# LSTM over 128 steps on one core: first chunk of x ahead of the weights, zero products before the projections, Wh's last quarter in two halves

## The chip, the cores and the metric

The kernel runs on one core of one Trainium2 chip. The metric is the device time of one execution in microseconds; three executions of the kernel before had a median of 704.18 us (703.56 to 704.55). Engines are named as in the profile: PE multiplies (PEld loads its stationary operand), DVE and ACT work element by element, POOL reduces over partitions, SP and ACT issue the DMAs (as SPq and ACTq).

## The reference

```
x = x + lstm(x, h0, Wx, Wh, b)        # x: 32 x 128 x 512, h0: 32 x 512, Wx, Wh: 512 x 2048
xW = einsum('ntd,dg->ntg', x, Wx) + b
for t in range(128):
    a = xW[t] + h @ Wh
    i, f, o = sigmoid(a[:, :512]), sigmoid(a[:, 512:1024]), sigmoid(a[:, 1024:1536])
    g = tanh(a[:, 1536:])
    c = f * c + i * g                  # c starts at 0, h at h0
    h = o * tanh(c)
    out[t] = x[t] + h
```

Each step needs the h of the step before, so the 128 steps are a chain.

## The kernel before

**Layout.** The batch of 32 and four blocks j of hidden units fill the 128 partitions of the gates: a step's gates are one PSUM bank of 128 x 512 (`gates[:, s % PB, :]`, PB = 4 banks in turn). One logical product `x[t] @ Wx` is 4 row quarters m of the contraction times 4 column blocks j; the four j stand beside each other in the array and run together. In the steady state both weights are split into a high and a low half precision part, and a step is 48 products with Wx (`product`, `x_product`) done ahead of time and 48 with Wh (`recurrent`).

**The start.** In the first steps the split weights are not there yet, so the kernel works in full precision on the raw weights. `x_full` forms the x part of steps 0 to 3 from chunk 0 of x (four steps; turned by DVE into `x_first`) and `wx_raw`: 4 quarters m, 4 steps, 4 blocks j. An f32 product stands in the trace as two records, so these are 128 records. `h_full_product` forms the recurrent part of step 0 from h0 and `wh_raw`, quarter by quarter, each behind a wait for its 1 MB transfer (`wh_in[m]`). Steps 1 to 7 use `first_recurrent`, also on `wh_raw`. `warm_in(n)` is n rounds of four products with zeros that fill the time in which PE would stand idle; in the program before, three rounds stand ahead of the last quarter of Wh and ten behind it, while ACT and DVE work out h of step 0.

**What PE waits for at the start.** `open_bank` clears the four banks with products of zeros. Four products spread the bias over bank PB; ACT copies it into the four banks (`seeded`) and keeps it in `bias_units`. `x_full` waits for the seeds, for `x_turned` and for each quarter of Wx.

**The queues.** SP issues, in this order: Wx quarters 0 and 1, chunk 1 of x (four transfers of 64 KB, one for each j), Wx quarter 2, h0 (4), Wx quarter 3, the four quarters of Wh; then chunks 2 and 3 of x behind waits for `x_turned`, and the residual rows `x_res` (8). ACT issues the bias and the four transfers of chunk 0 of x. Both kinds of rows are read from the same memory; a row of x is 512 bytes, a row of a weight quarter 8 KB.

**Work beside it.** ACT and DVE find the largest element of Wx, from it a scale, and cut each of the eight halves q of Wx into a high part (`weight_hi`, ACT) and a low part (`weight_lo`, DVE). Low parts 6 and 7 stand in `first_jobs(0)`, that is behind DVE's work of step 0. `first_product(4)`, whose products stand between steps 1 and 2 on PE, waits for all of them.

Of the kernel before, what the change touches and what calls it, by code (L numbers as in the profile page):

```python
# [11 lines left out]
P = 128  # L12
# [7 lines left out]
RAW = BODY  # L20
PARTS = 2
WARM_START = 3
MAX_SEED_EXP = 60
# [13 lines left out]
def lstm_kernel(nc: bass.Bass, x: bass.AP, h0: bass.AP, wx: bass.AP, wh: bass.AP, bias: bass.AP,  # L37
# [21 lines left out]
    with ctx:  # L59
# [57 lines left out]

        gates = ctx.enter_context(nc.psum_tensor("gates", [P, PB + 1, GC], F32))

        wx_in = [sem(f"wx_in{m}") for m in range(M)]  # L120
        wh_in = [sem(f"wh_in{m}") for m in range(M)]
        h0_loaded = sem("h0_loaded")
# [80 lines left out]
        def _(sp):  # L203
# [23 lines left out]
            for n in range(2):  # L227
                sp.sem_inc(out_stored[n], OUT_FREE)
            for m in range(M):
                sp.dma_start(wx_raw[:, m, :], wx_rows[m, :, :]).then_inc(wx_in[m], 16)  # L230
                if m == 1:
                    load_x(0, 1)
                if m == 2:
                    for j in range(J):
                        sp.dma_start(h0_in[Q * j:Q * j + Q, :], h0_rows[j, :, :]).then_inc(h0_loaded, 16)
            for m in range(M):
                sp.dma_start(wh_raw[:, m, :], wh_rows[m, :, :]).then_inc(wh_in[m], 16)
            sp.wait_ge(x_turned, 1)
            load_x(0, 2)
# [41 lines left out]
        def _(act):  # L281
# [36 lines left out]
            def step(i, s):  # L318
# [14 lines left out]
                for f in range(PARTS):  # L333
                    act.wait_ge(c_ready, PARTS * now + f + 1)
                    act.activation(of_blocks(tc[:, u, :], f), of_units(c[:, u, :], f), ACT.Tanh)\  # L335
                       .then_inc(tc_ready, 1)
                seed(i, s + PB)
                if known(i) and now < 2:
                    weight_sum(wh_raw, wh_part, now, 0, G * H, wh_max[:, now:now + 1], wh_sums_ready)
# [11 lines left out]

            act.dma_start(bias_row[:, :], bias_rows).then_inc(bias_loaded, 16)
            for j in range(J):
                act.dma_start(x_raw[Q * j:Q * j + Q, 0, :, :], x_units[0, j, :, :, :])\  # L354
                   .then_inc(x_raw_loaded[0], 16)
            act.wait_ge(spare_ready, 1)
            act.activation(spare[:, 2:3], spare[:, 0:1], ACT.Sigmoid)
# [10 lines left out]
            act.wait_ge(wx_scale_ready, 1)  # L368
            for q in range(2 * M):
                weight_hi(wx_raw, wx_part, wx_scale, q, wx_hi_ready)  # L370
                if q == 1:
                    first_hi()
# [15 lines left out]
        def _(dve):  # L388
# [107 lines left out]
            def first_jobs(s):  # L496
                if s == 0:
                    for q in (6, 7):
                        weight_lo(wx_raw, wx_part, wx_scale, q, wx_hi_ready, wx_lo_ready)
                if s == 1:  # L500
                    step_scales(0, 1)
                    x_max_of(0, 2)
                    x_turn_of(0, 2)
                    weight_top(wh_raw, 3, 0, HALF, wh_max[:, 3:4])
                if s == 2:
                    wh_scale_of()
                if s == 3:
                    floor_of()
                    x_scales(0, 2)
                    wh_pieces(0)  # L510
                    x_turn_of(0, 3)
                if s == 4:
                    x_lo(0, 2, 0)
                    wh_pieces(1, 2)
                if s == 5:
                    step_scales(0, 2)
                    x_scales(0, 3)
                    wh_pieces(3, 4)
                if s == 6:
                    x_lo(0, 2, 1)  # L520
                    x_max_of(0, 4)
                    wh_pieces(5, 6)
                if s == 7:
                    x_turn_of(0, 4)
# [100 lines left out]
            x_scales(0, 1)  # L625
            for q in range(6):
                weight_lo(wx_raw, wx_part, wx_scale, q, wx_hi_ready, wx_lo_ready)
# [13 lines left out]
        def _(pe):  # L641
# [21 lines left out]
            def h_full_product(s, m):  # L663
                for j in range(J):
                    last = nc.tensor.matmul(  # L665
                        gates[Q * j:Q * j + Q, s % PB, :], hT_full[:, s % 2, m, :],
                        raw_block(wh_raw, m, j), start=False, stop=m == M - 1, skip_group_check=True)
                return last

# [59 lines left out]
            def warm_in(count):  # L729
                for r in range(count):  # L730
                    for j in range(J):
                        nc.tensor.matmul(gates[Q * j:Q * j + Q, PB, :], zeros[:, 0:Q], zeros[:, :],
                                         start=False, stop=False, skip_group_check=True)

            pe.wait_ge(zeros_ready, 1)
            for n in range(PB):
                open_bank(n).then_inc(opened, 1)
            pe.wait_ge(ones_ready, 1)
            pe.wait_ge(bias_loaded, 16)
            for j in range(J):  # L740
# [3 lines left out]
                    start=True, stop=True, skip_group_check=True)  # L744
            last.then_inc(bias_spread, 1)
            pe.wait_ge(seeded, PB)
            pe.wait_ge(x_turned, 1)
# [5 lines left out]
            pe.wait_ge(hT_hi_ready, PARTS)  # L753
            for m in range(M):
                pe.wait_ge(wh_in[m], 16)
                last = h_full_product(0, m)
                if m == M - 2:
                    pe.wait_ge(bias_kept, 1)
                    warm_in(WARM_START)
            last.then_inc(gates_done, 1)  # L760
# [48 lines left out]
```

## Time and profile before

| | |
|---|---|
| median of 3 executions | 704.18 us |
| the profiled execution | 703.4 us |
| its span, first to last instruction | 701.3 us |
| mean granted TensorE clock | 0.999 |

The profiled execution took 2.1 us beyond its span. Times in rows are microseconds from the span's start; "mean ns of one" and durations in the rows by line are nanoseconds. A granted clock of 1.00 stands for full speed in the profile's windows even where products take twice as long; the durations of like products tell the two levels (1.2 and 2.4 GHz) apart.

### The profile page before, as it was taken

What the parts mean: (1) busy time and instruction counts of PE and PEld (TensorE: products, weight loads), DVE (VectorE), ACT (ScalarE), POOL (GpSimd) and SP (SyncE); (2) the same over time, 40 slices, a digit from 0 to 9 for tenths busy, and PEclk for the clock granted to TensorE, in tenths of its full rate; (3) what the DMA queues carried; (4) which work ended last, traced back from release to release, by engine and by line L of the source; (5) the groups of instructions that cost most, each with busy time, mean ns of one, the idle gap of its engine ahead of it and who ended that gap; (6) DMA issues with size and microseconds to landing.
All of it is one profiled execution on the core that took longest, in us unless ns stands there. A gap on an engine that the chain in (4) does not pass through costs nothing.

```text
span 701.3 us, 30245 instructions
## 1 busy us (share of the span) xinstructions
PE 687.3 (98%) x12240; PEld 322.7 (46%) x12240; DVE 503.5 (72%) x1865; ACT 325.6 (46%) x860; POOL 13.5 (2%) x40
## 2 busy tenths in 40 slices
PE   5999999999999999999999999999999999999996
PEld 1333444444444444444444444444444444444443
DVE  4788877777767777777777777777777777777664
ACT  5767535444444444443544444444444344454442
POOL 0000000000000000000000000000000000000000
PEclk9999999999999999999999999999999999999999
DMA  9701110111111011111011111101111101111100
GB/s 336 239 18 46 49 41 23 27 45 45 45 45 27 23 39 45 45 45 36 24 30 45 45 45 45 26 23 41 45 45 45 36 23 30 45 30 30 30 16 16
DMA packets 56724, 33.89 MB, mean 48 GB/s; under 512 B 6401, under 2 KB 55681, under 8 KB 55681
## 3 DMA queue, kind: packets, MB, share of 16 engines
q1 hardware_dynamic: 56032, 33.35, 17.1%
q10 hardware_dynamic: 674, 0.30, 0.2%
q8 instruction: 11, 0.18, 0.1%
q14 instruction: 7, 0.06, 0.0%
HBM read 25.24 MB, written 8.39 MB: 48 GB/s over the span
## 4 chain that ended last, share of the span: by engine, by line
PE 94%; DVE 3%; DMA 1%; ACT 1%; ACTq 0%; issue 0%; DVEq 0%
PE gates L644 45%; PE gates L651 44%; PE gates L665 3%; PE gates L658 2%; DMA x_raw<-in_x_dram 1%; DVE wh_part L412 1%; ACT tc L335 0%; ACT if_act L326 0%; DVE fc L534 0%; DVE ig L536 0%; DVE c L540 0%; ACTq L354 0%; DVE h_full L548 0%; DVE hT_full L552 0%; DVE out_buf L578 0%
## 5 line engine op out<-in xcount | busy, mean ns | idle before, releaser
L644 PE MATMUL gates<-wx_part,x_part 128*32 128x512 f16 x5952 | 342.7, 379 | 0.0
L651 PE MATMUL gates<-wh_part,hT 128*32 128x512 f16 x5760 | 332.0, 379 | 0.7 <-DVE hT L560 0.4
L644 PEld LDWEIGHTS gates<-wx_part,x_part 128*32 128x32 f16 x5952 | 160.1, 97 | 164.0 <-issue 4.3
L651 PEld LDWEIGHTS gates<-wh_part,hT 128*32 128x32 f16 x5760 | 146.0, 97 | 166.9 <-DVE hT L560 36.1
L326 ACT ACTIVATE if_act<-gates,unscale 128x256 f32<-128x256 f32 x128 | 60.6, 473 | 332.7 <-PE gates L651 318.1
L534 DVE TENSOR_TENSOR fc<-if_act,c 128x128 f32<-128x128 f32 x128 | 37.4, 292 | 126.6 <-ACT if_act L326 126.5
L556 DVE SCALAR_TENSOR_TENSOR h_part<-tc,h_scale,o_act 128x64 f16<-128x64 f32 x240 | 63.9, 266 | 30.3 <-ACT tc L335 30.1
L315 ACT ACTIVATE gates<-bias_units,seed_scale 128x512 f32<-128x512 f32 x124 | 83.2, 671 | 0.0
L335 ACT ACTIVATE tc<-c 128x64 f32<-128x64 f32 x256 | 60.0, 309 | 30.4 <-DVE c L540 30.4
L560 DVE STREAM_TRANSPOSE hT<-h_part 128x64 f16<-128x64 f16 x240 | 58.9, 245 | 8.3
L330 ACT ACTIVATE o_act<-gates,unscale 128x128 f32<-128x128 f32 x128 | 62.9, 492 | 0.0
L540 DVE TENSOR_TENSOR c<-fc,ig 128x64 f32<-128x64 f32 x256 | 46.5, 223 | 4.4
L328 ACT ACTIVATE g_act<-gates,unscale 128x128 f32<-128x128 f32 x128 | 46.0, 359 | 0.0
L567 DVE SCALAR_TENSOR_TENSOR h_part<-h,h_scale,h_part 128x128 f16<-128x128 f32 x120 | 42.3, 352 | 4.2
L578 DVE TENSOR_TENSOR out_buf<-h,x_res 128x128 f32<-128x128 f32 x128 | 43.7, 342 | 0.3
L571 DVE STREAM_TRANSPOSE hT<-h_part 128x128 f16<-128x128 f16 x120 | 37.4, 312 | 4.1
L536 DVE TENSOR_TENSOR ig<-if_act,g_act 128x128 f32<-128x128 f32 x128 | 37.4, 292 | 0.0
L428 DVE STREAM_TRANSPOSE x_turn<-x_raw 128x512 f32<-128x512 f32 x31 | 35.1, 1131 | 0.0
L563 DVE TENSOR_TENSOR h<-tc,o_act 128x128 f32<-128x128 f32 x128 | 32.1, 250 | 0.5 <-ACT tc L335 0.5
L303 ACT ACTIVATE x_part<-x_turn,x_scale 128x256 f16<-128x256 f32 x60 | 29.6, 493 | 0.2 <-issue 0.2
L665 PE MATMUL gates<-wh_raw,hT_full 128*32 128x512 f32 x256 | 29.2, 594 | 0.2 <-DVE hT_full L552 0.2
L460 DVE SCALAR_TENSOR_TENSOR x_part<-x_turn,x_scale,x_part 128x256 f16<-128x256 f32 x60 | 28.5, 475 | 0.0
(65 smaller groups left out, 182.6 us busy)
## 6 DMA issues: line engine op xcount, KB each, us to landing
x_res<-in_x_dram SPq DMA_DIRECT2D x128, 64.0 KB, 1.9
x_raw<-in_x_dram SPq DMA_DIRECT2D x124, 64.0 KB, 2.0
out_dram<-out_buf SPq DMA_DIRECT2D x124, 64.0 KB, 1.6
wx_raw<-in_L_cond_Wx_dram SPq DMA_DIRECT2D x4, 1024.0 KB, 8.4
wh_raw<-in_L_cond_Wh_dram SPq DMA_DIRECT2D x4, 1024.0 KB, 14.8
x_raw<-in_x_dram ACTq DMA_DIRECT2D x4, 64.0 KB, 7.5
out_dram<-out_buf SPq DMA_DIRECT2D x4, 48.0 KB, 1.6
h_in<-in_cond_dram SPq DMA_DIRECT2D x4, 16.0 KB, 8.1
```

Of the source, the lines that this page charges most:

```text
L315: act.activation(gates[:, s % PB, :], bias_units[:, :], ACT.Copy, scale=seed_scale[:, k % 2:k % 2 + 1]).then_inc(seeded, 1)
L326: act.activation(if_act[:, u, :, :].rearrange("p a c -> p (a c)"), bank[:, 0:2 * P], ACT.Sigmoid, scale=back).then_inc(if_ready, 1)
L328: act.activation(g_act[:, u, :], bank[:, 3 * P:4 * P], ACT.Tanh, scale=back).then_inc(g_ready, 1)
L330: act.activation(o_act[:, u, :].rearrange("p (a x) -> p x a", a=M), bank[:, 2 * P:3 * P].rearrange("p (x a) -> p x a", a=M), ACT.Sigmoid, ...
L335: act.activation(of_blocks(tc[:, u, :], f), of_units(c[:, u, :], f), ACT.Tanh)\
L540: nc.vector.tensor_tensor(out=of_units(c[:, u, :], f), in0=of_units(fc[:, :], f), in1=of_units(ig[:, :], f), op=ALU.add).then_inc(c_ready, 1)
L556: nc.vector.scalar_tensor_tensor(out=h_part[:, HI, mine], in0=tc[:, u, mine], scalar=to_h, in1=o_act[:, u, mine], op0=ALU.mult, op1=ALU.mu ...
L560: nc.vector.transpose(hT[:, 1 - u, HI, MW * f:MW * f + MW, :].rearrange("p m b -> p (m b)"), h_part[:, HI, mine]).then_inc(hT_hi_ready, 1)
L578: nc.vector.tensor_tensor(out=out_buf[:, k % 2, r, :].rearrange("p (x a) -> p x a", a=M), in0=h[:, :].rearrange("p (a x) -> p x a", a=M), ...
L644: last = nc.tensor.matmul(gates[Q * j:Q * j + Q, s % PB, :], x_part[:, a, s % CH, m, :], unit_block(wx_part, b, m, j), start=False, stop=F ...
L651: last = nc.tensor.matmul(gates[Q * j:Q * j + Q, s % PB, :], hT[:, s % 2, a, m, :], unit_block(wh_part, b, m, j), start=False, stop=stop, ...
L665: last = nc.tensor.matmul(gates[Q * j:Q * j + Q, s % PB, :], hT_full[:, s % 2, m, :], raw_block(wh_raw, m, j), start=False, stop=m == M - ...
```

## The change

- SP issues the first two transfers of chunk 0 of x ahead of everything else, ACT the other two ahead of the bias.
- A sixth PSUM bank takes the zero products. PE opens it, runs 5 rounds of zeros, then the bias products, then 8 rounds of zeros, and only then waits for the seeds. The three rounds ahead of the last quarter of Wh stay, without the wait for `bias_kept`.
- The last quarter of Wh comes in two transfers of half the columns, each with a semaphore of its own, and PE's products with it are cut into two sets of 256 columns, each behind its own wait.
- The last high part of Wx (q = 7) is made in ACT's step 0, and low part 5 moves behind DVE's work of step 0.

```
-        gates = ctx.enter_context(nc.psum_tensor("gates", [P, PB + 1, GC], F32))
+        gates = ctx.enter_context(nc.psum_tensor("gates", [P, PB + 2, GC], F32))
...
+            for j in range(J // 2):
+                sp.dma_start(x_raw[Q * j:Q * j + Q, 0, :, :], x_units[0, j, :, :, :])\
+                  .then_inc(x_raw_loaded[0], 16)
             for m in range(M):
                 sp.dma_start(wx_raw[:, m, :], wx_rows[m, :, :]).then_inc(wx_in[m], 16)
...
-            for m in range(M):
+            for m in range(M - 1):
                 sp.dma_start(wh_raw[:, m, :], wh_rows[m, :, :]).then_inc(wh_in[m], 16)
+            for e in range(2):
+                sp.dma_start(wh_raw[:, M - 1, HALF * e:HALF * e + HALF],
+                             wh_rows[M - 1, :, HALF * e:HALF * e + HALF]).then_inc(wh_last[e], 16)
...
+                if known(i) and now == 0:
+                    weight_hi(wx_raw, wx_part, wx_scale, 2 * M - 1, wx_hi_ready)
...
-            act.dma_start(bias_row[:, :], bias_rows).then_inc(bias_loaded, 16)
-            for j in range(J):
+            for j in range(J // 2, J):
                 act.dma_start(x_raw[Q * j:Q * j + Q, 0, :, :], x_units[0, j, :, :, :])\
                    .then_inc(x_raw_loaded[0], 16)
+            act.dma_start(bias_row[:, :], bias_rows).then_inc(bias_loaded, 16)
...
-            for q in range(2 * M):
+            for q in range(2 * M - 1):
                 weight_hi(wx_raw, wx_part, wx_scale, q, wx_hi_ready)
...
-                    for q in (6, 7):
+                    for q in (5, 6, 7):
                         weight_lo(wx_raw, wx_part, wx_scale, q, wx_hi_ready, wx_lo_ready)
...
-            for q in range(6):
+            for q in range(5):
                 weight_lo(wx_raw, wx_part, wx_scale, q, wx_hi_ready, wx_lo_ready)
...
+            def h_last_product(e):
+                for j in range(J):
+                    last = nc.tensor.matmul(
+                        gates[Q * j:Q * j + Q, 0, GC // 2 * e:GC // 2 * e + GC // 2],
+                        hT_full[:, 0, M - 1, :], raw_block(wh_raw, M - 1, j)[:, 2 * e:2 * e + 2, :],
+                        start=False, stop=True, skip_group_check=True)
+                return last
...
+            open_bank(PB + 1)
+            warm_in(WARM_OPEN)
             pe.wait_ge(ones_ready, 1)
             pe.wait_ge(bias_loaded, 16)
...
+            warm_in(WARM_FIRST)
             pe.wait_ge(seeded, PB)
...
-            for m in range(M):
+            for m in range(M - 1):
                 pe.wait_ge(wh_in[m], 16)
-                last = h_full_product(0, m)
-                if m == M - 2:
-                    pe.wait_ge(bias_kept, 1)
-                    warm_in(WARM_START)
+                h_full_product(0, m)
+            warm_in(WARM_START)
+            for e in range(2):
+                pe.wait_ge(wh_last[e], 16)
+                last = h_last_product(e)
```

SP's queue from its start, before. The names in it are the SBUF tensor and the input that it is filled from; line 237 is Wh.

```order
L230 DMA wx_raw<-in_L_cond_Wx_dram 128x2048 x2
L206 DMA x_raw<-in_x_dram 32x4x128 x4
L230 DMA wx_raw<-in_L_cond_Wx_dram 128x2048
L235 DMA h_in<-in_cond_dram 32x128 x4
L230 DMA wx_raw<-in_L_cond_Wx_dram 128x2048
L237 DMA wh_raw<-in_L_cond_Wh_dram 128x2048 x4
L206 DMA x_raw<-in_x_dram 32x4x128 x8
L211 DMA x_res<-in_x_dram 32x4x128 x8
```

The same queue of the changed kernel, where line 233 is chunk 0 of x and line 245 the halves of Wh's last quarter.

```order
L233 DMA x_raw<-in_x_dram 32x4x128 x2
L236 DMA wx_raw<-in_L_cond_Wx_dram 128x2048 x2
L209 DMA x_raw<-in_x_dram 32x4x128 x4
L236 DMA wx_raw<-in_L_cond_Wx_dram 128x2048
L241 DMA h_in<-in_cond_dram 32x128 x4
L236 DMA wx_raw<-in_L_cond_Wx_dram 128x2048
L243 DMA wh_raw<-in_L_cond_Wh_dram 128x2048 x3
L245 DMA wh_raw<-in_L_cond_Wh_dram 128x1024 x2
L209 DMA x_raw<-in_x_dram 32x4x128 x8
```

Two issues came in at the front and one more at the end of Wh; the order of all that was there is as before.

PE around the last quarter of Wh, before (line 665 is the recurrent product on raw weights, line 732 zeros).

```order
L665 MATMUL gates<-wh_raw,hT_full 32x512 [waits wh_in2]
L665 MATMUL gates<-wh_raw,hT_full 32x512 x3
L732 MATMUL gates<-zeros 32x512 [waits bias_kept]
L732 MATMUL gates<-zeros 32x512 x11
L665 MATMUL gates<-wh_raw,hT_full 32x512 [waits wh_in3]
L665 MATMUL gates<-wh_raw,hT_full 32x512 x3
L732 MATMUL gates<-zeros 32x512 x40
```

The same place of the changed kernel (line 683 is `h_last_product`, line 751 zeros).

```order
L676 MATMUL gates<-wh_raw,hT_full 32x512 [waits wh_in2]
L676 MATMUL gates<-wh_raw,hT_full 32x512 x3
L751 MATMUL gates<-zeros 32x512 x12
L683 MATMUL gates<-wh_raw,hT_full 32x256 [waits wh_last0]
L683 MATMUL gates<-wh_raw,hT_full 32x256 x3
L683 MATMUL gates<-wh_raw,hT_full 32x256 [waits wh_last1]
L683 MATMUL gates<-wh_raw,hT_full 32x256 x3
L751 MATMUL gates<-zeros 32x512 x40
```

The four products behind one wait have become eight of half the columns behind two.

DVE behind its work of step 0, before (line 578 adds the residual, line 412 is a low part of Wx, line 534 begins step 1).

```order
L563 TENSOR_TENSOR h<-tc,o_act 128x128
L578 TENSOR_TENSOR out_buf<-h,x_res 128x128
L412 SCALAR_TENSOR_TENSOR wx_part<-wx_raw,wx_scale,wx_part 128x1024 x2
L534 TENSOR_TENSOR fc<-if_act,c 128x128
L536 TENSOR_TENSOR ig<-if_act,g_act 128x128
```

The same place of the changed kernel.

```order
L574 TENSOR_TENSOR h<-tc,o_act 128x128
L589 TENSOR_TENSOR out_buf<-h,x_res 128x128
L423 SCALAR_TENSOR_TENSOR wx_part<-wx_raw,wx_scale,wx_part 128x1024 x3
L545 TENSOR_TENSOR fc<-if_act,c 128x128
L547 TENSOR_TENSOR ig<-if_act,g_act 128x128
```

Three low parts stand there instead of two, ahead of step 1's first product of f and c.

## Rows read from the trace of the kernel before

**Rows 1.** The chain of waits, 0 to 75 us: start, us, what.

```profile
2.95 7.44 DMA x_raw<-in_x_dram
...
11.61 15.23 PE gates L658 x128
26.84 2.58 PE gates L665 x24
29.41 0.65 PE gates L732 x12
30.06 0.90 PE gates L665 x8
...
36.95 2.59 PE gates L644 x48
39.54 3.44 PE gates L665 x32
```

**Rows 2.** Line 658 from 11.5 to 14.1 us, and from 14.5 us on.

```profile
L658 PE MATMUL gates<-wx_raw,x_first x12: 1033/1061/1061, 11.6 to 13.3; 128*32 128x512 f32 x12
...
L658 PE MATMUL gates<-wx_raw,x_first x116: 592/592/657, 14.1 to 26.2; 128*32 128x512 f32 x116
```

**Rows 3.** Line 741, the products that spread the bias.

```profile
L741 PE MATMUL gates<-bias_row,ones x8: 1056/1056/1057, 3.2 to 4.0; 1*32 1x512 f32 x8
```

**Rows 4.** ACT at the start, in order of time.

```profile
0.73 0.52 ACTq L352 DMA_DIRECT2D bias_row<-in_L_cond_b_dram  x1
...
5.22 2.05 ACT L361 ACTIVATE gates<-gates 128x512 f32<-128x512 f32 x4 [0.25 <-PE gates L741]
```

**Rows 5.** Wx: its first two issues and landings, then its last two.

```profile
L230 SPq DMA_DIRECT2D wx_raw<-in_L_cond_Wx_dram x2: 400/411/422, 0.9 to 1.3; - x2
...
DMA to landing us min/median/max: 4.9/6.3/7.8
...
L230 SPq DMA_DIRECT2D wx_raw<-in_L_cond_Wx_dram x2: 423/434/445, 4.2 to 6.6; - x2
...
DMA to landing us min/median/max: 9.0/9.1/9.1
```

**Rows 6.** Wh: issues and landings of its quarters 1 to 3.

```profile
L237 SPq DMA_DIRECT2D wh_raw<-in_L_cond_Wh_dram x3: 432/432/432, 7.6 to 8.5; - x3
...
DMA to landing us min/median/max: 13.1/16.5/20.0
```

**Rows 7.** Chunk 2 of x, issued behind Wh: issues and landings.

```profile
L206 SPq DMA_DIRECT2D x_raw<-in_x_dram x4: 339/432/433, 11.5 to 12.9; - x4
...
DMA to landing us min/median/max: 14.5/14.7/16.9
```

**Rows 8.** Two stretches by engine; the last columns are granted clock, DMA share, GB/s.

```profile
20.00:25.00 5.00, 5.00 (x52) 1.57 (x48) 5.00 (x6) 5.00 (x6) 0.00 (x0) 1.00 1.00 414
25.00:29.00 4.00, 4.00 (x44) 1.29 (x40) 2.34 (x2) 2.27 (x3) 0.00 (x0) 1.00 1.21 225
```

**Rows 9.** The four residual transfers of chunk 0: issues and landings.

```profile
L211 SPq DMA_DIRECT2D x_res<-in_x_dram x4: 431/434/3144, 20.5 to 24.6; - x4
...
DMA to landing us min/median/max: 5.1/7.5/8.2
```

**Rows 10.** ACT: high parts 2 to 7 of Wx; its first instruction of step 1.

```profile
20.94 6.33 ACT L288 ACTIVATE wx_part<-wx_raw,wx_scale 128x1024 f16<-128x1024 f32 x6
...
37.02 0.47 ACT L326 ACTIVATE if_act<-gates,unscale 128x256 f32<-128x256 f32 x1 [1.76 <-PE gates L665]
```

**Rows 11.** DVE: the residual add of step 0, low parts 6 and 7, step 1's first half of h.

```profile
33.91 0.40 DVE L578 TENSOR_TENSOR out_buf<-h,x_res 128x128 f32<-128x128 f32 x1
34.22 2.48 DVE L412 SCALAR_TENSOR_TENSOR wx_part<-wx_raw,wx_scale,wx_part 128x1024 f16<-128x1024 f32 x2
37.53 0.29 DVE L534 TENSOR_TENSOR fc<-if_act,c 128x128 f32<-128x128 f32 x1 [0.83 <-ACT if_act L326]
...
39.04 0.24 DVE L552 STREAM_TRANSPOSE hT_full<-h_full 128x64 f32<-128x64 f32 x1
```

More of the change, by code:

```diff
@@ L21 @@
 PARTS = 2
+WARM_OPEN = 5
+WARM_FIRST = 8
 WARM_START = 3
@@ L116, in lstm_kernel @@
         spare = sb("spare", [P, 3], F32)
-        gates = ctx.enter_context(nc.psum_tensor("gates", [P, PB + 1, GC], F32))
+        gates = ctx.enter_context(nc.psum_tensor("gates", [P, PB + 2, GC], F32))
         wx_in = [sem(f"wx_in{m}") for m in range(M)]
-        wh_in = [sem(f"wh_in{m}") for m in range(M)]
+        wh_in = [sem(f"wh_in{m}") for m in range(M - 1)]
+        wh_last = [sem(f"wh_last{e}") for e in range(2)]
         h0_loaded = sem("h0_loaded")
@@ L731, in warm_in @@
                     for j in range(J):
-                        nc.tensor.matmul(gates[Q * j:Q * j + Q, PB, :], zeros[:, 0:Q], zeros[:, :],
+                        nc.tensor.matmul(gates[Q * j:Q * j + Q, PB + 1, :], zeros[:, 0:Q], zeros[:, :],
                                          start=False, stop=False, skip_group_check=True)
```

## The prediction

> **What bounds the kernel now.** I read the page first, then the chain of waits at the start, then the transfers that the chain's first products wait for, then ACT and DVE around steps 0 and 1. The chain shows the place: the change works on what lies ahead of 30.96 us, the end of step 0's gates, and on steps 0 and 1; all behind that repeats step by step, to the end of the span at 701.3 us. In the chain, chunk 0 of x is issued at 2.95 us and lands at 10.39; PE begins on it at 11.61 and from there has work without a break: 15.23 us of `x_full`, 2.58 for three quarters of Wh, 0.65 of zeros, 0.90 for the last quarter, which ends at 30.96 [rows 1]. So the landing of x is a bound now, and the length of the work behind it. That work is longer than it need be: its first 12 records take 1061 ns each, the other 116 take 592 [rows 2]. The first are at the lower of the two clock levels (1.2 GHz), as the bias products were, 6.5 us earlier [rows 3]; the higher level came at 14.1, after 2.5 us of work.
>
> The weights are a second bound close behind. The two pairs of issues of Wx put its landings at 5.8 and 9.1, 13.2 and 15.7 [rows 5] (issue plus time to landing). Wh's quarters 1 to 3 land at 7.6 + 13.1 = 20.7, 8.1 + 16.5 = 24.5 and 8.5 + 20.0 = 28.5 [rows 6]. PE comes to the last at 30.06, 1.5 us after it is there. Whatever makes PE earlier by more than that runs into this landing.
>
> **When PE could begin.** Its path to `x_full` becomes: five openings, five rounds of zeros, bias products, seeds. The four openings of before end where the bias products begin, about 3.2 us [rows 3]; a fifth makes 3.6. A round of zeros is 0.65 / 3 = 0.22 us at the higher level [rows 1], so 0.43 at the lower; five make 2.2, ending at 5.8. The bias was issued at 0.73 [rows 4] and its products began at 3.2 [rows 3], so it needs at most 2.5 us; as the third issue of ACT, one per 0.5 us [rows 4], it goes out at 1.8 and lands by 4.3, hidden by the zeros. The bias products are two passes, 1056 ns long at the lower level and 0.87 us apart [rows 3], 1.9 us in all, or half of that at the higher: they end at 6.8 to 7.7. The seeds need 0.15 us and 2.05 us of ACT [rows 4], so PE may begin at 9.0 to 9.9; the eight rounds of zeros (1.7 to 3.5 us) fill most of that time. The x itself, now first in both queues, cannot need more than a 1 MB quarter did, 4.9 us [rows 5], so it is there by 1.8 + 4.9 = 6.7 and turned a little over a microsecond later; Wx's first quarter is issued 0.9 us later than before and has 0.25 MB ahead of it, so lands at about 7.3. Neither decides. I take 9.5 for the start, and the higher level there, since PE has then worked for some 8 us almost without a break; if it is still low, 1.3 us are to be added, which the next part shows to be covered.
>
> Here a row and a rule differ. A 64 KB piece of x that was issued at 2.95 landed at 10.39 [rows 1], behind a 1 MB transfer that had been issued at 1.3 and landed at 9.1 [rows 5]: a small transfer did not overtake a large one of the other queue. If the bias, issued beside Wx's first quarter, meets that, it lands at about 7.0 and PE begins at 10.2 to 11.1. The Trainium skill (DMA: Bandwidth & Descriptors, section on queues, rings and completion order) says that each DMA engine takes turns between the queues packet by packet; by it the bias lands near 4.3 and the sum is the one above. By the row the start moves from 9.5 to about 10.6, and, as the next part shows, the end of step 0 hardly moves.
>
> **What PE has then.** At the higher level `x_full` takes 12.7 us for 116 records, so 13.8 to 14.0 for 128 (its second stretch runs from 14.1 to 26.84 [rows 1, 2]). The gain on 15.23 is 1.3. PE then needs 2.58 + 0.65 more and comes to the last quarter at 9.5 + 13.8 + 3.2 = 26.5 (26.0 to 27.0; 27.2 to 28.1 with a late bias). Of the weights before it only Wh's quarter 2 is near: it lands at 24.5, and is asked for at 9.5 + 13.8 + 1.7 = 25.0.
>
> **The last quarter's landing.** The same bytes go ahead of it as before. Bound from below: from Wx's last landing to that of Wh's quarter 1 there are two quarters in 5.0 us, 2.5 each; two more at that rate land at 25.7. Bound from above: the 28.5 of before, plus what half rows cost. Nothing here shows 4 KB rows; the cheapest end is nothing, the dearest that this megabyte moves like the stretch with the 512 byte rows of x, at 225 GB/s instead of 414 [rows 8], 2.1 us more: 30.6. As 4 KB is nearer to 8 KB than to 512 bytes, I take 0.1. Why the last two quarters took 3.8 and 4.0 us instead of 2.5 is only half seen: chunk 2 of x, issued behind them from 11.5 on, landed from about 26.2 [rows 7], before the last quarter, so they were in part served together. Chunk 2 is issued about a microsecond sooner now (SP is through with Wh at 10.4, three issues of 0.45 later than before, and x is turned by then), so nothing separates them further. I take 28.1, near the upper row.
>
> Splitting pays here: behind the last landing there is half of the quarter's 0.90 us of products, 0.45, and a tenth for the wait. Step 0's gates end at 28.1 + 0.5 = 28.6 instead of 30.96: 2.3 us earlier. PE alone would allow 26.5 + 0.9 = 27.4, so most of the 3.6 us that PE could have won is covered by the wait for Wh.
>
> **Steps 0 and 1.** ACT: the moved high part is 6.33 / 6 = 1.06 us, and ACT stood idle for 1.76 us before step 1's first instruction [rows 10], so it is hidden with 0.7 to spare; without that cover it would delay step 1 by its 1.06. DVE: low parts end at 34.22 + 3 x 1.24 = 37.94 instead of 36.7, but step 1 wants to begin at 37.53 [rows 11]: 0.41 late. The first half of h, ready at 39.04 + 0.24 = 39.28 [rows 11], would be ready at 39.69, while PE comes to it at 36.95 + 2.59 = 39.54 [rows 1]: 0.15 us on the path. In the next steps nothing was added. What is late next is the residual: `out_buf` of step 0 is added at 33.91 [rows 11], and would be at 31.6. Its last transfer is issued at 24.6 and lands 5.1 to 8.2 later, between 29.7 and 32.8 [rows 9]. So DVE waits there 0 to 1.2 us, and what it waits pushes the three low parts and step 1. I take 0.2. The first split products ask for the low parts of Wx only in their last third, after 38.7, so 37.94 is early enough.
>
> **The sum.** 2.3 - 0.15 - 0.2 = 2.0 us, rounded. On the profiled execution's own 703.4 us that is 701.4; the median of the three runs is 0.8 us higher, so 704.2 - 2.0 = 702.2.
>
> **The rivals.** *PE decides, not the transfer*: if the last half lands near its lower bound, 25.7, the gates end at 26.9 to 27.9, and the gain is 3.1 to 4.1, less 0.15 to 0.35 for DVE: 700.2 to 701.4. For it speaks that the wire was not slower up to 24 us (414 GB/s [rows 8]); against it, the two late landings.
> *The clock falls while PE waits*: PE stands idle from about 26.5 to 28.1, in two pieces. If it falls to the lower level, the last half products cost 0.45 more, and the ten rounds of zeros behind them take four at 0.43 and six at 0.22, with the 2.5 us of [rows 2] to come back: 3.0 us, where h is ready 39.28 - 36.95 = 2.3 us behind the gates. Together 1.1 us: gain 0.9, 703.3. Against it speaks only that PE's wait is short: the one idle time ahead of products at the lower level lasted 6.5 us, and those ahead of it were at that level too. The Trainium skill (TensorE: Matmul & The Clock Gate, part on the clock gate) has the idle engine go back to the lower level, which speaks against placing a wait there.
> *Half rows are slow*: at the price above, the last half lands at up to 30.6, the gates end at 31.1, and the result is 704.7 at worst, 703.4 in the middle.
> *Slower*: the transfers issued behind Wh overtake its last half. They are 16 of 64 KB, 1.05 MB, at 225 GB/s [rows 8] 4.7 us. Chunk 2 did pass the last quarter on the way [rows 7]. All of them on top of 28.5 make 33.2; the gates end at 33.7, and the kernel takes 2.9 us more, 707.1. It decides from a landing of about 31.8 on (30.96 + 1.4 - 0.15 - 0.5 + 0.1). Against it: they are issued behind Wh as before.
> *The start does not move as meant* (bias late): PE comes to the last quarter at 27.2 to 28.1, still not after the landing; 702.2 as well.
>
> **How the numbers follow.** A measurement of this kernel tells 0.2%, 1.4 us, from no change. The transfer decides, near its old time, bias early or late: 0.60, 701.2 to 702.6. PE decides: 0.13. Clock: 0.09. Slow half rows or a late residual: 0.12. Overtaken: 0.06. Faster holds the first two, less a tail of the first where the residual costs its full 1.2 us: 0.71. Same takes that tail, the clock and most of the half rows: 0.22. Slower is the last and a rest: 0.07. The range leaves out the lowest part of the second case and the upper ends: 700.3 to 703.7.
>
> **What would show it.** In the profile after: x turned before 8 us and `x_full` beginning at 9.0 to 9.9 with all its records near 592 ns; PE's last products with Wh (256 columns) behind two waits for a DMA, ending near 28.6; DVE's third low part ending just after ACT's first result of step 1; steps from there on as long as before. The prediction is wrong if PE does not wait for the last half, if rows of more than 1 us stand among the zeros behind it, or if the add of the residual waits by more than half a microsecond.

## The result, and the profile after

The changed kernel takes 702.74 us on the median of 13 executions (701.52 to 703.39), the kernel before 704.30 (703.46 to 705.21): ratio 0.9974, 95% interval 0.9966 to 0.9981, a gain of 1.3 to 2.4 us. The profiled execution took 701.94 us with a span of 700.2.

The chain of waits of the changed kernel, 0 to 75 us (start, us, what), answers to [rows 1]:

```profile
9.84 19.00 DMA wh_raw<-in_L_cond_Wh_dram
28.88 0.68 PE gates L683 x8
29.59 0.48 ACT if_act L335
...
31.92 3.64 PE gates L676 x32
35.56 2.59 PE gates L655 x48
38.17 3.64 PE gates L676 x32
41.81 2.59 PE gates L655 x48
44.40 3.45 PE gates L676 x32
```

Where x's landing and 19 us of products stood, there is one transfer: the last half of Wh, issued at 9.84 and landed at 28.84. Step 0's gates end at 29.56 instead of 30.96, 1.40 us sooner. The product behind step 1's gates begins at 35.56 instead of 36.95, still 1.39 sooner; the one behind step 2's at 41.81 instead of 42.98 (39.54 + 3.44), 1.17 sooner. From there on the steps are as long as before.

PE in order of time (start, us, instructions, idle time before and its releaser):

```profile
1.34 2.31 PE L745 MATMUL gates<-zeros 128*128 128x512 f16 x5 [1.34 <-POOL zeros L275]
3.58 2.32 PE L751 MATMUL gates<-zeros 128*32 128x512 f16 x20
5.84 1.93 PE L762 MATMUL gates<-bias_row,ones 1*32 1x512 f32 x8
7.70 3.46 PE L751 MATMUL gates<-zeros 128*32 128x512 f16 x32
10.99 13.90 PE L669 MATMUL gates<-wx_raw,x_first 128*32 128x512 f32 x128
24.73 2.74 PE L676 MATMUL gates<-wh_raw,hT_full 128*32 128x512 f32 x24
27.30 0.81 PE L751 MATMUL gates<-zeros 128*32 128x512 f16 x12
27.95 0.60 PE L683 MATMUL gates<-wh_raw,hT_full 128*32 128x256 f32 x8
28.88 0.64 PE L683 MATMUL gates<-wh_raw,hT_full 128*32 128x256 f32 x8 [0.33 <-DMA wh_raw<-in_L_cond_Wh_dram]
```

Three things are to be seen. `x_full` is short, 13.90 us, and line 669 by itself shows that every record of it is at the higher level. But it begins only 0.62 us before its old 11.61. And PE waits 0.33 us for the last half only: PE and the transfer are nearly level here.

```profile
L669 PE MATMUL gates<-wx_raw,x_first x128: 592/592/594, 11.0 to 24.3; 128*32 128x512 f32 x128
L751 PE MATMUL gates<-zeros x52: 494/634/634, 3.6 to 10.7; 128*32 128x512 f16 x52
```

The zeros ahead of it (second row) stood at the lower level until the end, 634 ns, where the same form takes 379 ns later (L751 from 27.3 us on). ACT and DVE:

```profile
4.00 1.12 DVE L616 STREAM_TRANSPOSE x_first<-x_raw 128x512 f32<-128x512 f32 x1 [2.82 <-DMA x_raw<-in_x_dram]
...
32.52 0.40 DVE L589 TENSOR_TENSOR out_buf<-h,x_res 128x128 f32<-128x128 f32 x1
32.83 3.67 DVE L423 SCALAR_TENSOR_TENSOR wx_part<-wx_raw,wx_scale,wx_part 128x1024 f16<-128x1024 f32 x3
36.40 0.30 DVE L545 TENSOR_TENSOR fc<-if_act,c 128x128 f32<-128x128 f32 x1
```

```profile
7.90 2.05 ACT L372 ACTIVATE gates<-gates 128x512 f32<-128x512 f32 x4 [4.20 <-PE gates L762]
```

x is turned at 5.12. The seeds end at 9.95, so the eight rounds of zeros, which run to 11.0, hold PE by a microsecond. The three low parts run straight into step 1, without the 0.83 us of idle time of [rows 11]. The residual is added without a wait.

### The profile page after: what moved, and what is told of

It reads as the page before. It is cut to its first block, busy times and chain, and to the rows that moved or that the text cites. A ratio compares the mean times of both kernels' runs of the same rounds, so it can differ in the third digit from the quotient of the medians.

```text
span 700.2 us, 30368 instructions
## 1 busy us (share of the span) xinstructions
PE 692.3 (99%) x12301; PEld 322.8 (46%) x12301; DVE 504.5 (72%) x1865; ACT 325.5 (46%) x860; POOL 13.6 (2%) x40
## 3 DMA queue, kind: packets, MB, share of 16 engines
q1 hardware_dynamic: 56464, 33.48, 17.4%
## 4 chain that ended last, share of the span: by engine, by line
PE 92%; DVE 3%; DMA 3%; SPq 1%; ACT 1%; issue 0%; DVEq 0%
PE gates L655 45%; PE gates L662 44%; DMA wh_raw<-in_L_cond_Wh_dram 3%; PE gates L676 3%; DVE wh_part L423 1%; ACT tc L344 0%; ACT if_act L335 0%; SPq L209 0%; DVE fc L545 0%; DVE ig L547 0%; SPq L236 0%; SPq L241 0%; DVE c L551 0%; SPq L243 0%; DVE h_full L559 0%
## 6 DMA issues: line engine op xcount, KB each, us to landing
wh_raw<-in_L_cond_Wh_dram SPq DMA_DIRECT2D x3, 1024.0 KB, 13.9
```

## Experiments

The theory (A): once x comes first, the landing of Wh's last quarter sets the end of step 0, and it is late because the 512 byte rows of x that SP issues behind Wh are moved beside it. Rivals: the zeros make the gain (B); half rows cost (C); the landing is late for a reason of its own (D). Times of step 0's end are from the profiled execution of each, one for each kernel. All ratios are to the kernel before, in runs on the same chip.

| kernel | x_full from, us long | last landing of Wh | step 0 ends | median | ratio (95%) |
|---|---|---|---|---|---|
| before | 11.61, 15.23 | 28.5 | 30.96 | 704.30 | 1 |
| the change | 10.99, 13.90 | 28.84 | 29.56 | 702.74 | 0.9974 (0.9966 to 0.9981) |
| e4 x first only | 8.78, 15.98 | 29.3 | 30.44 | 702.31 | 0.9971 (0.9960 to 0.9982) |
| e8 zeros only | 11.70, 15.56 | 28.9 | 31.38 | 703.75 | 0.9987 (0.9978 to 0.9996) |
| e1 no zeros | 8.54, 15.24 | 28.7 | 29.45 | 702.37 | 0.9980 (0.9971 to 0.9989) |
| e2 whole quarter | 10.88, 13.90 | 28.8 | 29.96 | 702.83 | 0.9986 (0.9976 to 0.9995) |
| e7 low part 5 back | 10.71, 13.90 | 29.0 | 29.74 | 701.92 | 0.9965 (0.9952 to 0.9979) |
| e3 held back | 10.90, 13.90 | 27.9 | 28.95 | 701.31 | 0.9959 (0.9946 to 0.9971) |
| e5 held back, no zeros | 7.87, 15.48 | 27.9 | 28.6 | 701.69 | 0.9957 (0.9943 to 0.9970) |
| e6 e5 with low part 5 back | 8.78, 15.85 | 27.6 | 28.78 | 700.76 | 0.9945 (0.9931 to 0.9958) |
| e9 e6, bias first, 5 rounds | 8.07, 15.53 | 27.3 | 28.07 | 700.51 | 0.9950 (0.9936 to 0.9964) |
| e10 before, held back | 11.89, 16.30 | 27.1 | 32.31 | 704.48 | 1.0002 (0.9993 to 1.0011) |
| e11 x first, held back | 8.74, 15.37 | 27.4 | 28.58 | 701.01 | 0.9959 (0.9945 to 0.9973) |

**e4, x first only.**

```
 (kernel before)
+            for j in range(J // 2):
+                sp.dma_start(x_raw[Q * j:Q * j + Q, 0, :, :], ...).then_inc(x_raw_loaded[0], 16)
             for m in range(M):
...
-            for j in range(J):
+            for j in range(J // 2, J):
                 act.dma_start(x_raw[Q * j:Q * j + Q, 0, :, :], ...)
+            act.dma_start(bias_row[:, :], bias_rows).then_inc(bias_loaded, 16)
```

> The kernel before with one part of the change alone: two transfers of chunk 0 of x issued first by SP, two by ACT ahead of the bias. Theory A: x_full begins at about 8.3 us at the lower clock level, PE comes to the last quarter at 26.8, waits for it until about 28.5 and ends step 0 at 29.4; that is 1.5 us sooner than before, nearly the whole gain of the change (702.8). Rival B: without the zeros the gain is 0.2 to 0.5 us.

One part alone gains as much as the whole change (0.9971 against 0.9974). As the source of the whole gain, B falls; e1 and e8 show what the zeros do by themselves. Its PE timeline around the last quarter:

```profile
8.78 15.98 PE L661 MATMUL gates<-wx_raw,x_first 128*32 128x512 f32 x128 [2.23 <-ACT gates L364]
24.59 2.75 PE L668 MATMUL gates<-wh_raw,hT_full 128*32 128x512 f32 x24
27.16 0.82 PE L735 MATMUL gates<-zeros 128*32 128x512 f16 x12
29.33 1.07 PE L668 MATMUL gates<-wh_raw,hT_full 128*32 128x512 f32 x8 [1.35 <-DMA wh_raw<-in_L_cond_Wh_dram]
```

PE stands idle for 1.35 us, for the transfer. By the trace step 0 ends 0.5 us sooner than before, not 1.5; the landing was at 29.3 in this execution. The median gained more than this one profile shows.

**e1, no zeros ahead of the projections** (`WARM_OPEN = 0`, `WARM_FIRST = 0` in the changed kernel).

> The changed kernel without the zero products ahead of the projections (no 5 rounds ahead of the bias products, no 8 behind them). Theory A, the last half of Wh's landing (28.84 us in the changed kernel's trace) and no longer PE's start sets the end of step 0: x_full begins at about 8.3 us, its first dozen records at the lower clock level (15.2 us in all), PE comes to the last quarter at about 26.7 instead of 27.95, and the end of step 0's gates stays at the landing plus 0.5, 28.9 to 29.6; the time is that of the changed kernel within 0.5 us. Rival B, the zeros are what brought the gain, since PE's work behind x was what counted: without them step 0 ends 1.3 us later (30.8) and the kernel is as slow as before (704.3).

```profile
4.39 1.93 PE L762 MATMUL gates<-bias_row,ones 1*32 1x512 f32 x8 [0.74 <-DMA bias_row<-in_L_cond_b_dram]
8.54 15.24 PE L669 MATMUL gates<-wx_raw,x_first 128*32 128x512 f32 x128 [2.23 <-ACT gates L372]
...
26.84 0.60 PE L683 MATMUL gates<-wh_raw,hT_full 128*32 128x256 f32 x8
28.77 0.64 PE L683 MATMUL gates<-wh_raw,hT_full 128*32 128x256 f32 x8 [1.33 <-DMA wh_raw<-in_L_cond_Wh_dram]
```

As A had it: PE comes to the last quarter 1.1 us sooner without the zeros, waits 1.33 instead of 0.33 us, and step 0 ends at 29.45. The zeros buy 1.3 us in `x_full` and pay 2.4 for it in its start. The first row shows the bias landing at about 4.4, so it was not held behind Wx's first megabyte. That one lands at about 6.9 in the changed kernel, as DVE's wait for it shows:

```profile
6.88 2.29 DVE L418 TENSOR_REDUCE wx_max<-wx_raw 128x1 f32<-128x2048 f32 x1 [1.76 <-DMA wx_raw<-in_L_cond_Wx_dram]
```

By the rule of the Trainium skill on the queues (DMA: Bandwidth & Descriptors, section on queues, rings and completion order) that the prediction weighed, the bias was to land at about 4.3; the trace of e1 agrees with that time. It does not settle the rule, since ACT issued the bias at 1.63, just ahead of that megabyte's issue by SP at 1.77, and e9 below shows a piece of x that was held.

**e8, zeros only** (the kernel before with the sixth bank, 5 and 8 rounds).

> The kernel before with the sixth bank and the zero products alone (5 rounds ahead of the bias products, 8 behind them), x and Wh as before. x is turned at 11.5 us as before, and PE has worked up to about 11.2. Theory A: all records of x_full take 592 ns, it lasts 13.9 instead of 15.2 us, PE comes to the last quarter at 28.8, just behind its landing of 28.5, and step 0 ends at 29.7, 1.2 us sooner: 703.1. So the zeros would gain alone what x first gains alone, and the two don't add up, since the landing covers the second. Rival: zeros don't bring the level up (all 52 records of them in the changed kernel took 494 to 634 ns), x_full's first dozen take 1061 ns again, and nothing changes: 704.3.

```profile
5.34 1.06 PE L745 MATMUL gates<-bias_row,ones 1*32 1x512 f32 x8
6.33 1.91 PE L734 MATMUL gates<-zeros 128*32 128x512 f16 x32
11.70 15.56 PE L660 MATMUL gates<-wx_raw,x_first 128*32 128x512 f32 x128 [3.45 <-issue]
```

Neither came out. In this execution the level rose early: the bias products took 1.06 us instead of 1.93 and eight rounds 1.91 instead of 3.46. So the zeros were through at 8.2, PE stood idle for 3.45 us until x was there, and `x_full` began at the lower level again. Two of its 11 executions, 702.25 and 702.47 us, lie 1.1 us and more below the other nine (703.59 to 704.05); that those are the ones in which the level held is likely, but was not profiled. The other nine too lie below the median of the kernel before measured beside them, 704.62, and the interval of the ratio leaves out no change. So the zeros alone gain something, which this profile, with its step 0 ending 0.42 us later than in the profile of before, does not show.

**e2, the last quarter whole.**

```
-            for e in range(2):
-                sp.dma_start(wh_raw[:, M - 1, HALF * e:...], ...).then_inc(wh_last[e], 16)
+            sp.dma_start(wh_raw[:, M - 1, :], wh_rows[M - 1, :, :]).then_inc(wh_last[0], 16)
...
+            pe.wait_ge(wh_last[0], 16)
+            last = h_full_product(0, M - 1)
```

> The changed kernel with the last quarter of Wh in one transfer and one set of products over all columns, behind one wait. Theory A: behind the landing stand 0.90 us of products instead of 0.45, and the landing stays near 28.8; step 0 ends 0.2 to 0.4 us later than in the changed kernel (29.8 to 30.0). Rival C, rows of 4 KB make the last quarter land later: the landing moves from 28.84 to 28.5 or sooner and the time does not change, or falls.

Landing 28.80, end 29.96: 0.40 later, by the 0.43 us of products more behind the landing. Half rows cost nothing that can be seen in one profile of each (C falls).

**e7, low part 5 back** (`first_jobs(0)` with halves 6 and 7 and six low parts ahead, in the changed kernel).

> The changed kernel with low part 5 of Wx back ahead of step 0, nothing else. Theory A: the cost of the move is 0.2 us on the path, in the second of the full precision steps (3.64 instead of 3.44 us for its 32 records); undone, step 0 ends as in the changed kernel (29.5) and the step after next is 0.2 us sooner. In the median that is below what can be measured. Rival: the move was needed, DVE's low parts end after 30.0 and hold up step 0 by 0.3 us or more.

```profile
24.29 4.87 DVE L423 SCALAR_TENSOR_TENSOR wx_part<-wx_raw,wx_scale,wx_part 128x1024 f16<-128x1024 f32 x4
30.27 0.29 DVE L545 TENSOR_TENSOR fc<-if_act,c 128x128 f32<-128x128 f32 x1 [1.11 <-ACT if_act L335]
```

DVE still stood idle for 1.11 us ahead of step 0, and the 32 records at 38.33 us took 3.45 instead of 3.64 us. In the profile the move cost 0.2 us and covered nothing; the ratios (0.9965 and 0.9974) can't tell the two kernels apart.

**e3, held back.**

```
+            sp.wait_ge(wh_last[1], 16)
+            load_residual(0, 0)
-            sp.wait_ge(x_turned, 1)
-            load_x(0, 2)
             sp.wait_ge(x_turned, 2)
+            load_x(0, 2)
             load_x(0, 3)
-            load_residual(0, 0)
             load_residual(0, 1)
```

> The changed kernel with all that SP issues behind Wh held back until the last half of Wh has landed: the residual of chunk 0 first, then chunks 2 and 3 of x, then the residual of chunk 1. Theory A with its second part, that the last half is late because the 512 byte rows of x are moved beside it: the last half lands at 27.5 to 28.0 instead of 28.84, PE never waits for it, step 0 ends at 28.9 (PE alone), and the kernel gains 0.5 to 0.7 us, if the first residual, now landing at about 31.5, does not hold up DVE. Rival D, the last half is late for a reason of its own (one DMA engine 1.3 us behind the others since about 14 us): it lands at 28.5 or later and nothing is gained.

Issues of Wh (line 243 is its first three quarters, line 245 the halves of the last) and the times to landing of all five, of the changed kernel and then of e3. The last landing is the sum of the last issue and the longest time:

```profile
L243 SPq DMA_DIRECT2D wh_raw<-in_L_cond_Wh_dram x3: 443/449/477, 7.9 to 8.9; - x3
L245 SPq DMA_DIRECT2D wh_raw<-in_L_cond_Wh_dram x2: 432/432/433, 9.4 to 9.8; - x2
...
DMA to landing us min/median/max: 11.9/15.9/19.0
```

```profile
L243 SPq DMA_DIRECT2D wh_raw<-in_L_cond_Wh_dram x3: 433/447/462, 8.1 to 9.1; - x3
L245 SPq DMA_DIRECT2D wh_raw<-in_L_cond_Wh_dram x2: 432/432/432, 9.6 to 10.1; - x2
...
DMA to landing us min/median/max: 12.4/16.3/17.9
```

The landing moves from 28.84 to 27.93 (28.0 by the rounded rows) although SP issued it 0.2 us later. The medians in these rows are quarter 2's, 8.9 + 15.9 = 24.8 and 9.1 + 16.3 = 25.4; from there to the last landing it is 4.0 us in the changed kernel and 2.5 us in e3, a megabyte's time as for the first quarters of Wh (2.5, from [rows 5, 6]). So 1.5 us came from what is moved beside it, and D falls for that part. All profiles agree: without holding back the last quarter lands at 28.5 to 29.3 us, 4.0 or 4.1 behind quarter 2; held back it lands at 27.1 to 27.9, 2.5 behind quarter 2 in five profiles and 3.6 in e10.

D holds for the rest. Two rows of e3, by engine (the last columns are granted clock, DMA share and GB/s), show that hardly anything is moved in the last two microseconds ahead of the landing:

```profile
26.00:27.00 1.00, 1.00 (x16) 0.25 (x12) 1.00 (x1) 1.00 (x2) 0.00 (x0) 1.00 0.20 70
27.00:28.00 1.00, 1.00 (x20) 0.43 (x16) 1.00 (x2) 1.00 (x2) 0.00 (x0) 1.00 0.02 8
```

By the DMA share only one or a few of the 16 DMA engines are still at work there; the last section follows that lag.

PE no longer waits (its 16 records of line 683 stand without a gap from 27.86), step 0 ends at 28.95, and the ratio is 0.9959.

**e10, held back in the kernel before.** Same edit, waiting on `wh_in[3]`.

> The kernel before with the holding back alone. Theory A: the last quarter of Wh lands 1.0 to 1.6 us sooner than 28.5, but PE comes to it only at 30.06 because x is turned at 11.5: step 0 ends at 30.9 to 31.0 as before, no change (704.3). Rival: transfers behind Wh slow PE or ACT in another way, and the kernel gains 0.5 us or more without any earlier start.

Landing 27.1 instead of 28.5, ratio 1.0002: PE comes to it at 31.4, so nobody waits for it. (Step 0 ends late in this profile because `x_full` took 16.30 us.) Holding back gains only where x comes first; x first gains without it too (e4), up to the landing.

**e11, x first and held back**, two edits of the kernel before, no zeros ahead of the projections, no halves, no moved parts.

> The kernel before with two edits: chunk 0 of x first, and what SP issues behind Wh held back. Theory A: x_full from about 8.6 us, 15.2 to 16.0 us long, PE at the last quarter at 27.0 to 27.9, which has landed by then or lands within 0.5 us: step 0 ends at 28.0 to 28.9, and steps behind have no moved low part to wait for: 700.8, 1.5 us faster than x first alone, and than the whole change. Rival: halves and zeros are needed as well, and it ends at 29.5 like the change, 702.5.

Step 0 ends at 28.58 and the ratio is 0.9959: these two gain 0.41%, the change 0.26%; their intervals overlap a little.

**e5, held back and no zeros.**

> Held back and without the zero products ahead of the projections, both at once. With what SP issues behind Wh held back, PE itself set the end of step 0 (no wait for Wh, gates to 28.95 us), and the zeros cost PE 1.0 us (it came to the last quarter at 27.86 with them, at 26.84 without). Theory A: PE comes there at about 26.8, meets a landing of 27.2 to 27.9, and step 0 ends at 27.9 to 28.5, that is 0.5 to 1.0 us before the held back kernel: 700.5 us on the median. Rival: the landing follows PE's instruction count through the 16 KB instruction packet, and lies at 28.4 or later without the zeros: nothing gained.

Step 0 ended 0.35 us before e3's, but the kernel was no faster. The rows say why:

```profile
32.30 0.39 DVE L589 TENSOR_TENSOR out_buf<-h,x_res 128x128 f32<-128x128 f32 x1 [0.78 <-DVE h L574]
```

```profile
29.23 2.30 DMA x_res<-in_x_dram
...
37.94 0.64 PE L676 MATMUL gates<-wh_raw,hT_full 128*32 128x512 f32 x4 [0.76 <-DVE hT_full L563]
```

DVE waited 0.78 us at the add of the residual, its three low parts came later, and PE waited 0.76 us for step 1's h. The last of the residual's four transfers was issued at 29.2 and landed 3.0 us later, at 32.2, which is where the wait ends.

**e6, the same with low part 5 back.**

> As the one before, and low part 5 of Wx back ahead of step 0, where DVE stood idle 1.1 to 3.7 us in the kernels so far. Theory A: DVE ends its low parts at about 27.6, before step 0's first result at 28.5 to 29.0; the products with Wh of step 2 take 3.44 us again instead of 3.64, and the whole is 0.2 us below the one before, 700.3. Rival: DVE is then late for step 0 and step 0 itself grows by up to 0.5 us.

With two low parts there DVE has room: it waits 0.34 us for the residual and still stands idle 0.54 us ahead of step 1. 700.76 us, ratio 0.9945, the lowest ratio of the study, if 0.5 us more than was expected. `x_full` began at 8.78, 0.9 us later than in e5, since PE waited for the bias until 4.62.

**e9, bias first on ACT, 5 rounds behind its products, none ahead.**

> Held back, low part 5 back, the bias again first on ACT, no zeros ahead of its products and 5 rounds behind them. Theory A: bias products from 3.7 to 5.6 us, seeds by 7.8, x_full from about 7.9, and PE at the last quarter by 26.5 at either clock level; the last half lands at 27.6 to 27.9 and step 0 ends at 28.1 to 28.4, 0.4 to 0.7 us before the held back kernel without zeros and with low part 5 back (28.78): 700.2. Rival: the landing follows as before whatever PE does, at 28.1 or later, or x is turned late; no gain on that kernel (700.8).

Step 0 ends at 28.07, 0.7 us before e6's, and waits for the last landing again (27.35). In the ratio (0.9950) it can't be told from e6. Part of the rival came as well: x was turned only at 7.97, and `x_full` began right behind that, at 8.07. Line 365 is ACT's two transfers of x, now its second and third issue:

```profile
L365 ACTq DMA_DIRECT2D x_raw<-in_x_dram x2: 396/420/444, 1.3 to 1.7; - x2
...
DMA to landing us min/median/max: 2.0/3.6/5.1
```

The first landed 2.0 us behind its issue, as SP's two did (2.0 and 2.4). The second, issued at 1.7 beside the first megabyte of Wx (SP, 1.77), took 5.1 and landed at 6.8; the megabyte landed at 7.2. For this piece the row that the prediction set against the rule was the right one. Why the bias, issued a tenth of a microsecond earlier in e1, was not held is not shown.

## Why the prediction held, and where it missed

The forecast was 702.2 us, 2.0 us less than before; measured are 1.3 to 2.4. The likeliest case, that the transfer decides, is the one that came. That the total fits is in part luck. Between the two profiles the gain is 1.1 us, little more than half of the forecast: the landing and the way behind it took 0.9 away, and the residual, counted with 0.2, cost nothing. Term by term:

- **x and its turn**: forecast before 8 us, measured 5.12. Bias by 4.3: 4.4 in e1.
- **The start of `x_full`** missed. Forecast were 9.0 to 9.9 us, measured 10.99. The step that failed is the one that hid the eight rounds of zeros behind the seeds. By the prediction's own prices at the lower level, bias products to 7.7 and 3.5 us of rounds, they end at 11.2, not at 9.9. They did: the 8 rounds took 3.46 us, at the lower level nearly throughout, and outlasted the seeds by a microsecond. The prediction's other range, 10.2 to 11.1, holds the measured start, but it assumed a late bias, which did not come. PE had worked from 1.34 us on almost without a break, and the level came at about 11 in this execution, at about 5 in that of e8.
- **The length of `x_full`**: 13.8 forecast, 13.90 measured, all at 592 ns.
- **The last landing** was put at 28.1 and came at 28.84; the bounds, 25.7 and 30.6, hold it. Half rows were priced at 0.1 and cost none (e2). What the prediction saw only half are two causes: rows of x moved beside the last quarter, which e3 shows to be worth 1.5 us, and a lag of one part of the transfers by about 1.3 us (last section). In the kernel before it is this lag, not x, that made quarter 2 land 3.8 us behind quarter 1.
- **Products behind the landing**: 0.5 forecast, 28.84 to 29.56 is 0.7. Two passes of 256 columns need 0.43; the rest is the way from the landing to the first product and to ACT.
- **End of step 0**: forecast 2.3 us sooner, measured 1.40 in the profile. Both the start and the landing were late; as one covers the other, it is the landing that counts (0.7 us of the 0.9, the way behind it the other 0.2).
- **DVE's third low part**: 0.15 forecast, 0.2 measured (3.64 instead of 3.44 us), shown by e7.
- **The residual**: 0.2 forecast, none measured in the changed kernel, where it landed at 32.0 and was added at 32.52. The mechanism is real: in e5, where its transfers start later, the add waited 0.78 us and PE 0.76.

The rival with the clock did not come: PE waited 0.33 us here, and 1.33 in e1, and the ten rounds behind took 2.34 us as before. The gain in the medians (1.56 us, by the ratio 1.8) is larger than the 1.1 us between the two profiled spans. From the product behind step 1's gates to the end of the span it is 664.3 to 664.6 us in every profile but that of e5, so what varies stands ahead of it. `x_full` that begins at the lower level took 15.23 to 16.30 us in nine profiles, and that of before is the shortest, while it took 13.90 in all four with thirteen rounds and x first. So the profile of before is a favourable one, which fits the larger gain in the medians; the other executions were not profiled.

## What to carry to other kernels

Find the second bound before removing the first: here the last quarter of Wh landed only 1.5 us before PE came to it. PE came there 2.1 us sooner (27.95 instead of 30.06) and 1.4 came through, and one part of the change brought as much as all of it. A transfer that is waited for is made late by what is issued behind it too; holding back what nobody needs yet took 1.3 to 1.4 us off the medians (e11 against e4, e3 against the change), though the intervals of the ratios overlap. Splitting took 0.4 us off the end of step 0 in one profile (e2), and filling with zeros gained nothing that shows beside x first (e1). Rounds of zeros cost their own time when they stand on the path to a product that is ready sooner. And where one transfer is late, ask whether all of it is: here most of it had landed more than 2 us before the rest.

## What the runs showed of the hardware

- The level of PE's clock did not follow from how long PE had worked. In the changed kernel it was the lower one over nearly all of 9.5 us of openings, zeros and bias products (634 and 1057 ns records), in e8 it rose during the first rounds, with the same instructions. 3.45 us of idle time brought the lower level back (e8); 1.33 us did not (e1). The Trainium skill (TensorE: Matmul & The Clock Gate, part on the clock gate) calls the moment of the rise variable from run to run, by half a microsecond either way. The traces agree that it varies, but by much more, and the measurement decides: with the same instructions it came at about 5 us in e8 and at about 11 in the changed kernel.
- The last quarter of Wx landed at 7.4 + 10.0 = 17.4 in the changed kernel and at 7.6 + 8.3 = 15.9 in e1; the first held ACT and DVE up by 1.5 us more (without harm here). In the first, one packet of instructions (0.02 MB) was moved between 13 and 16 us, in the second one between 18 and 20. Wx's last issue and landing in the changed kernel:

```profile
L236 SPq DMA_DIRECT2D wx_raw<-in_L_cond_Wx_dram x1: 451/451/451, 7.4 to 7.4; - x1
...
DMA to landing us min/median/max: 10.0/10.0/10.0
```

The queue of instructions from 13 to 16 us of the changed kernel (packets, MB, share):

```profile
q8 instruction: 1, 0.02, 2.1%
```

Wx's last issue and landing in e1, and then its queue of instructions from 18 to 20 us:

```profile
L236 SPq DMA_DIRECT2D wx_raw<-in_L_cond_Wx_dram x1: 423/423/423, 7.6 to 7.6; - x1
...
DMA to landing us min/median/max: 8.3/8.3/8.3
```

```profile
q8 instruction: 1, 0.02, 3.2%
```

e2, with the packet in the same place as the changed kernel, has the late landing too (7.4 + 10.0). The zeros move the packet: it starts at 13.9 to 14.0 us in the four profiles with thirteen rounds and x first, at 16.3 with five rounds (e9), and at 18.0 to 19.8 without them where x comes first.

A transfer's landing stands in the trace as 16 counts, as many as there are DMA engines, and it has landed with the last of them. The packet has 16 KB and takes about 1.0 us. The lag is that of the last count behind the 15th; all in us:

| kernel | packet starts at | lag of the last megabyte ahead of the growth | lag of the next one | last quarter (or half) of Wh: 15th count, last count |
|---|---|---|---|---|
| before | 21.84 | 0.02 (Wh 1) | 1.33 (Wh 2) | 25.84, 28.48 |
| the change | 14.04 | 0.05 (Wx 2) | 1.32 (Wx 3) | 26.47, 28.84 |
| e1 | 18.61 | 0.00 (Wh 0) | 1.33 (Wh 1) | 26.33, 28.73 |
| e11 | 18.94 | 0.07 (Wh 0) | 1.37 (Wh 1) | 26.09, 27.43 |
| e10 | 22.91 | 0.10 (Wh 2) | 1.19 (Wh 3) | 25.93, 27.12 |

In all thirteen profiles the lag grows with the first megabyte whose last count comes after the packet's end, by 0.5 to 1.5 us in twelve and by 0.1 in e4, and from there it stays to Wh's last quarter, where only the rows of x add to it. So 15 sixteenths of the last quarter were there at 25.8 us in the kernel before, 2.6 us ahead of the rest. Of these 2.6 about 1.3 came with the packet and 1.3 with the rows of x: holding back took only the second part away (28.48 to 27.12, where the 15th count stood still, 25.84 and 25.93). That the packet sits on one DMA engine and holds up what is queued there is an inference from these times; moving the packet alone was not tried.
